# A third PSUM bank and a reordered VectorE stream in the first 117 units of a state-space recurrence

**Trace summary.** How to read it: one execution, slowest core, us unless ns; L and a number is a source line. 1 busy time by engine, 2 the same in 40 slices (tenths; PEclk the granted TensorE clock), 3 DMA queues, 4 the chain that set the end, 5 groups by cost and what they waited for, 6 DMA issues and landing times.

```text
span 3416.2 us, 42981 instructions
## 1 busy us (share of the span) xinstructions
PE 3114.9 (91%) x15139; PEld 2546.9 (75%) x15139; DVE 1826.1 (53%) x2476; ACT 1636.6 (48%) x2978; POOL 1370.1 (40%) x1367
## 2 busy tenths in 40 slices
PE   6455698999989899999999999999999999999998
PEld 3233577777777777788888888888888888888886
DVE  6699989898988986351331331322322313313345
ACT  7555576766767665362342432433423424324343
POOL 1087887878888786311111120121011111201224
PEclk8755799999999999999999999999999999999999
DMA  8859596886968775841230330422312303304355
GB/s 256 254 168 230 189 253 188 232 222 193 267 187 250 201 216 176 258 154 22 68 84 16 93 69 7 118 47 44 105 22 68 84 16 93 68 7 117 73 179 165
DMA packets 277801, 466.31 MB, mean 136 GB/s; under 512 B 31074, under 2 KB 106546, under 8 KB 277587
## 3 DMA queue, kind: packets, MB, share of 16 engines
q1 hardware_dynamic: 209104, 273.30, 27.5%
q0 software_dynamic: 66720, 189.87, 21.2%
q10 hardware_dynamic: 1762, 0.40, 0.1%
HBM read 366.33 MB, written 97.16 MB: 136 GB/s over the span
## 4 chain that ended last, share of the span: by engine, by line
PE 53%; DVE 2%; issue 2%; DMA 2%; ACT 1%; SPq 0%; POOL 0%; POOLq 0%; DVEq 0%; ACTq 0%
PE c_psH L1972 26%; PE c_psY L2013 25%; PE c_psT L1963 1%; DMA out<-d_y 1%; DMA raw<-in_w 1%; PE c_psY L2009 0%; DVE yst L1676 0%; DVE hl L1696 0%; ACT h L1429 0%; DVE hl L1701 0%; PE c_psT L2072 0%; DVE hh L1695 0%; DMA d_x1p<-x_d 0%; DVE wgt L1865 0%; ACT h L1431 0%
## 5 line engine op out<-in xcount | busy, mean ns | idle before, releaser
L1701 DVE TENSOR_TENSOR hl<-h,hh 128x512 fp32r<-128x512 f32 (+1 forms) x400 | 242.6, 607 | 1183.8 <-ACT hh L1433 1168.1
L1431 ACT ACTIVATE h<-c_psH,biases 128x512 f32<-128x512 f32 (+1 forms) x400 | 248.1, 620 | 1044.4 <-PE c_psH L1972 1016.3
L841 POOL TENSOR_TENSOR u<-dtxs,Bt 128x512 f32<-128x512 f32 x512 | 664.8, 1327 | 163.5 <-DVE b_psA L740 147.1
L740 DVE TENSOR_TENSOR_SCAN b_psA<-b_psA,b_few,u 128x512 f32<-128x512 f32 x512 | 657.0, 1283 | 61.1 <-ACT b_psA L608 59.5
L958 PE MATMUL b_psY<-ident,pr 128*128 128x128 f32 x2048 | 349.9, 310 | 206.4 <-DVE pr L747 188.2
L2013 PE MATMUL c_psY<-W2h,hh 128*128 128x512 f32 x1344 | 535.5, 398 | 2.1 <-DVE hl L1701 1.4
L2013 PE MATMUL c_psY<-W2l,hh 128*128 128x512 f32 x1344 | 525.7, 391 | 0.0
L2013 PE MATMUL c_psY<-W2h,hl 128*128 128x512 f32 x1344 | 524.6, 390 | 0.0
L1509 POOL DMA_INDIRECT xrow<-xt_d,slot_lists x80 | 84.7, 1059 | 1050.1 <-PE c_psT L1963 600.2
L958 PEld LDWEIGHTS b_psY<-ident,pr 128*128 128x128 f32 x2048 | 268.4, 158 | 291.3 <-DVE pr L747 238.9
L747 DVE TENSOR_TENSOR pr<-b_psA,Ct 128x512 f32<-128x512 f32 x512 | 354.3, 692 | 18.3 <-DMA Ct<-bc_d 0.5
(11 more groups left out here) (267 smaller groups left out, 5580.1 us busy)
## 6 DMA issues: line engine op xcount, KB each, us to landing
w<-ws_d POOLq DMA_DIRECT2D x224, 512.0 KB, 6.7
raw<-in_w SPq DMA_DIRECT2D x256, 256.0 KB, 2.8
Bt<-bc_d SPq DMA_DIRECT2D x64, 512.0 KB, 14.9
Ct<-bc_d SPq DMA_DIRECT2D x64, 512.0 KB, 19.1
xn<-in_x SPq DMA_DIRECT2D x8, 1024.0 KB, 6.4
xT_d<-xnT SPq DMA_DIRECT2D x8, 1024.0 KB, 8.5
dt_d<-a_dt SPq DMA_DIRECT2D x8, 1024.0 KB, 7.5
dtx_d<-a_dx SPq DMA_DIRECT2D x8, 1024.0 KB, 7.8
```

The lines of the kernel that those rows point to most:

```text
L740: nc.vector.tensor_tensor_scan(psA[q][:, :], psA[q][:, :], u[g % U_RING][:, :], carry[:, k:k + 1], ALU.mult, ALU.add).then_inc(s_h, 1)
L841: nc.gpsimd.tensor_tensor(u[g % U_RING][:, :], dtx[s % 2][:, :], Bt[n // TG][:, n % TG, :], ALU.mult)\
L1431: nc.scalar.activation(h32[:, 0:n * P], psH[j % 2][:, 0:n * P], ACT.Gelu, bias=b1[:, j - 1:j])
L1701: nc.vector.tensor_tensor(hl[j % 2][a], h32[a], hh[j % 2][a].bitcast(F32), ALU.subtract)\
```

**Old kernel.**

| what | value |
|---|---|
| time, median of 3 | 3421.21 us (3418.68 to 3423.66) |
| profiled execution: own time / span | 3417.97 us / 3416.2 us |
| TensorE busy, whole span | 3114.9 us (91%) |
| VectorE busy, whole span | 1826.1 us (53%) |
| ScalarE busy, whole span | 1636.6 us (48%) |
| GpSimd busy, whole span | 1370.1 us (40%) |
| scans, `recur` (L740) | 512, mean 1283 ns |
| weighings, `weigh` (L747) | 512, mean 692 ns |
| decays, `decay` (L608) | 512, mean 692 ns |
| first scan starts at | 173.62 us |

**Task.**

```python
def step(h, inp):                       # 4096 steps, h: 512 channels x 16 states
    dt_t, Bp_t, C_t, x_t = inp
    dA = jnp.exp(dt_t[..., None] * A)
    h = dA * h + (dt_t * x_t)[..., None] * Bp_t[:, None, :]
    y = jnp.einsum('bdn,bn->bd', h, C_t)
    return (h, y)
...
x = x + _layernorm(ssm(_layernorm(x)))  # ssm: the steps above, + x * D_skip
sh = gelu(xt @ sw1 + sb1) @ sw2 + sb2   # the shared expert, on every row
sh = sh + gelu(xt @ swd) @ swu
out = out + 0.2 * sh                    # out: the two chosen experts of each row
x = x + _layernorm(ffn(_layernorm(x)))
```

**Modification.** For units 0 to 116 the scans rotate over three banks: the two of `psA` and the first of the shared results, `psS[0]`. ScalarE issues the decay three units ahead instead of two. VectorE issues the scan of unit g + 1 ahead of the weighing of unit g, up to g = 117; from there on it is scan, weighing, scan, weighing over two banks, as before. TensorE's first write to the shared results waits in addition until `carry` has been copied from the lent bank.

```diff
+WIDE = 117
...
+        def bank(g):
+            if g < WIDE:
+                return (psA + psS[0:1])[g % 3]
+            return psA[(g - WIDE) % 2]
...
+            def keep(g):
+                k = g % NU
+                act.wait_ge(s_pd, g + 1)
+                nc.scalar.copy(carry[:, k:k + 1], bank(g)[:, CH - 1:CH]).then_inc(s_cd, 1)
+
             def decay(g):
-                s, n, old = g // NS, g % NS, g - 2
+                s, n, old = g // NS, g % NS, g - (3 if g < WIDE + 2 else 2)
                 if n == 0:
                     loaded(act, s)
+                if g == WIDE + 2:
+                    keep(old - 1)
                 if old >= 0:
-                    k = old % NU
-                    act.wait_ge(s_pd, old + 1)
-                    nc.scalar.copy(carry[:, k:k + 1], psA[g % 2][:, CH - 1:CH]).then_inc(s_cd, 1)
+                    keep(old)
                     act.wait_ge(s_cd, old + 1)
-                nc.scalar.activation(psA[g % 2][:, :], dts[s % 2][:, :], ACT.Exp,
+                nc.scalar.activation(bank(g)[:, :], dts[s % 2][:, :], ACT.Exp,
                                      scale=A_neg[:, s % DT, n:n + 1]).then_inc(s_dA, 1)
...
             decay(1)
+            decay(2)
...
-                if g + 2 < UNITS:
+                if g + 3 < WIDE + 2:
+                    decay(g + 3)
+                elif WIDE + 2 <= g + 2 < UNITS:
                     decay(g + 2)
...
             def recur(g):
-                k, q = g % NU, g % 2
+                k, a = g % NU, bank(g)
...
-                nc.vector.tensor_tensor_scan(psA[q][:, :], psA[q][:, :], u[g % U_RING][:, :],
+                nc.vector.tensor_tensor_scan(a[:, :], a[:, :], u[g % U_RING][:, :],
...
-                nc.vector.tensor_tensor(pr[g % PR_RING][:, :], psA[g % 2][:, :], C_of(g), ALU.mult)\
+                nc.vector.tensor_tensor(pr[g % PR_RING][:, :], bank(g)[:, :], C_of(g), ALU.mult)\
...
-                if g < UNITS:
-                    recur(g)
+                if g <= WIDE:
+                    if g == 0:
+                        recur(0)
+                    recur(g + 1)
+                    weigh(g)
+                elif g < UNITS:
+                    if g > WIDE + 1:
+                        recur(g)
                     weigh(g)
...
             def down(b, j):
                 if j == 0:
                     after(pe, s_yev, b * BT)
+                    if b == 0:
+                        pe.wait_ge(s_cd, WIDE)
```

**Forecast.** VectorE was taken to set the pace in the recurrence of the first chunk and a half. Savings of 12 us, less 3.6 for full DMA engines, plus 1 at unit 85, made some 9 us: 3412 us, range 3404 to 3420.

**After the run.** The edit hardly moved the run time (-0.28%).

The kernel takes 3407.61 us (median of 8 runs, 3405.92 to 3416.18), against 3418.61 us for the kernel before in 8 runs (3417.03 to 3423.66). The ratio is 0.9972 with a 95% interval of 0.9963 to 0.9981, so about 9.6 us less (6 to 13).

The account below looks back on a forecast made before the run.

Parts of the forecast that it names:

- The overlap: On VectorE, an unrelated scan between scan and weighing makes both joints overlap: 1.80 us a unit, saving 0.12 us.
- It removes no wait by itself: Third bank: ScalarE still gets about the same time from a weighing to the scan needing the bank, so no gain alone.
- The order needs the bank: VectorE's new order of scans and weighings is possible only because of the third bank; no size given.
- TensorE sets the pace from unit 101, so the gain there is slack: From about unit 101 shared blocks occupy TensorE, so VectorE's saving counts only for 101 units, 12 us.
- Full DMA engines take 3.6 us back, and 1 us comes from the wait at unit 85: Units 50 to 80: 3.6 us saved mostly becomes waits; unit 85: the 3.89 us wait may shrink about 1 us.
- The strongest way to the other side, 3424 us,: Scans don't overlap unrelated instructions, full DMA engines eat the 0.04 us gap, weighings reach TensorE late at pass ends: 3424 us.

**Why the prediction came out near, and which of its steps failed.**

The kernel became 9.6 us faster (ratio 0.9972, 0.9963 to 0.9981; medians 3418.61 and 3407.61 us). The forecast was 3412 us, some 9 us less, from a saving on VectorE, less what full DMA engines take back. The main cause is the one forecast. With the scan of the next unit put between a scan and its weighing, VectorE no longer finishes one instruction before it starts the one that reads its result, and a unit takes 1.777 us instead of 1.925. Of the 17.3 us that this is worth over 117 units, 7.7 are given back at the end of the first chunk, where the DMA engines are full. That the sum agreed is in part luck: the saving of a unit was put too small and the late units at nothing, the third bank was given no gain of its own, and against these the loss behind the DMA engines was put at less than half of what it was.

**The overlap: right, mis-sized.** The prediction took 1.20 + 0.60 us for a unit and 0.12 us for the saving, from how a scan overlapped the weighing ahead of it before. Measured are 1.19 + 0.59 us and a saving of 0.148 us, a quarter more. The baseline was part of the miss: 1.32 + 0.605 us is 1.925, not 1.92, and both joints came out 0.01 us shorter. The Trainium skill, "Vector Engine (DVE) Microarchitecture Reference", section "5.2 Measured stream behaviour on trn2", gives 1.0417 ns for a column and about 75 ns for an instruction, which makes an estimated 0.61 us for the weighing's 512 columns. The trace agrees: 0.59 to 0.61 us from the weighing's start to the next scan's, though the weighing's own record lasts 0.69 us.

**"It removes no wait by itself", said of the third bank: wrong.** With the bank and the decay three units ahead, but the old order on VectorE, the kernel took 3414.4 us, 4.4 us less than before (ratio 0.9987, 0.9978 to 0.9996). The prediction had counted the time from a weighing to the scan that needs its bank, which is no measure where ScalarE is held by something else. At the end of the first chunk ScalarE stands before a layer norm that waits for GpSimd, and the third bank lets it write one more decay ahead of that, so VectorE does one more unit before it has to wait. In all four kernels with the third bank and whole tables the scan of unit 86 starts 16.9 us behind GpSimd's first drive after the load of unit 80, in the kernel before 18.8 us: 1.93 us, whatever VectorE's order. A second wait, at unit 119 behind a burst of GELUs on ScalarE, is 2.99 us before and 1.72 us with the bank and the old order; with the new order it is 3.35 us, because the next scan takes its decay one weighing earlier. That is why bank and order don't add up in full: the second gain is used up, the first isn't. The remaining 0.9 us at unit 86 in the trace of the bank alone come from a load that landed that much earlier, and one trace can't tell whether the bank did that.

**The order needs the bank: right, with its price.** The new order on two banks took 3505 us, 86 us more than before: a unit of 2.82 us, with 0.95 us of waiting for the decay in each.

**TensorE sets the pace from unit 101, so the gain there is slack: wrong.** Counted from the first scan, the lead over the kernel before went on growing, from 8.4 us at unit 100 to 11.2 at unit 118, at about the same 0.148 us a unit, and it didn't vanish behind it: 10.4 us at units 120 to 128 and 10.3 at unit 160. The stretch cited for TensorE's pace, 600 to 750 us, lies a chunk and a half later and says nothing of the 385 to 425 us in question; besides, its row has VectorE at 136.44 us of 150, as busy as TensorE at 135.95, so it doesn't show which of the two sets the pace. Even so the late units bring little. The new order in units 86 to 117 saves 4.7 us, of which 2.3 to 2.4 are left at unit 128 in both pairs of kernels that differ by it; the rest goes to the longer wait at unit 119 (1.6 us) and to the step back into the old order (some 0.6 us). With the new order from unit 70 on the kernel took 3412.12 us, 2.3 us less than with the bank alone; with it in units 0 to 69 alone 3407.42 us, as much as the whole change within what the runs can tell.

**Full DMA engines take 3.6 us back, and 1 us comes from the wait at unit 85: right in kind, too small.** From unit 70 to unit 86 the lead fell from 11.9 to 6.6 us while 2.4 us were earned: 7.7 us lost. The waits there grew from 9.5 to 17.0 us. The cause is shown by taking the traffic away. With the sixteen loads of the second chunk's tables cut to 16 of 512 columns, the change was worth 19.5 us (3411.64 to 3392.18 us; 16.7 of it stood at unit 128) instead of 10, the longest wait between units 70 and 86 was 0.85 us, and the lead lost there was 0.6 us instead of 7.7. What goes through is set by one load, that of unit 80, for which ScalarE and GpSimd stand still. ScalarE's wait for it ended at 340.2 us in the kernel before, at 334.7 with the new order ahead of unit 70, and at 340.2 with the new order from unit 70 on. So the idea of the prediction, that the units inside the full stretch save nothing and those ahead of it keep their saving, is half right: what is earned inside is lost, but what was earned ahead is kept only as far as this load comes earlier. In the change that is 4.6 us of 11.9, counted from the first scan, and the bank's 1.93 us on top make the 6.55 us at unit 86. The larger part of the loss comes before the transfer starts. SyncE issues its transfers in order, and its queue was 18 us behind VectorE at this load in the kernel before and 24 us in the change, so 12.0 us of lead had become 6.2 at the issue; with the tables cut, the queue was 0.9 and 3.1 us behind. The wait at unit 85 shrank from 3.89 to 2.00 us (it now stands at unit 86), but not because GpSimd got a signal earlier: GpSimd itself stood 8.28 us for this load, and the layer norm started 15.3 us behind its first drive in both kernels.

The terms as they were measured, at unit 128 and counted from the first scan: 17.3 us earned, about 1 more in the weight splitting at unit 10 (3.4 us instead of 4.6), 7.7 lost in the full stretch, with the bank's 1.93 already counted against it, and some 0.4 in a longer wait at unit 119, which makes 10.2; the traces show 10.35.

**The strongest way to the other side, 3424 us,** needed a scan without overlap and weighings that hold up TensorE at pass ends. The first is refuted by the 1.19 us. Of the second nothing shows ahead of the full stretch: across the pass ends between units 32 and 64 the lead grows by an even 0.148 us a unit.

**What to carry to other kernels.**

Where one engine runs pairs of dependent instructions, put an independent one between them, and price it by the start-to-start times of a pair that already overlaps. Count what the reordering takes from the lead of the engine that feeds it: here it needed a third buffer, and at one of two waits (unit 119) it used up the very unit of lead that the buffer had given. And when the saving runs into a stretch in which the DMA engines are full, find the load on which the work behind it hangs, and look at when its queue issues it: only what brings that load forward goes through, here 4.6 us of 11.9, and making the units inside the stretch faster only makes the waits longer.

**What the runs showed of the hardware.**

A weighing whose own scan lies three instructions back starts 0.13 us sooner after the scan just ahead of it than one that reads that scan's result (1.19 against 1.32 us). In the second case it waits for the semaphore that the scan raises at its end; in the first its scan has long ended. The Trainium skill, "VectorE: DVE Perf Modes", section "The DRAIN you can't avoid", tells that chained instructions of this engine took the same time with a semaphore after each as with one after the last, and also that an instruction that isn't held starts before the one ahead has ended. The trace bears out the second: the weighing starts 1.19 us behind a scan of 1.30 us. The first isn't put to the test here, since every instruction raises its semaphore in both kernels; what costs the 0.13 us, 7% of a unit, is that the neighbour has to wait for the result of the one ahead.

In windows of 10 us the DMA share stood at 1.00 to 1.05 from 275 to 345 us in the kernel before, and at 0.92 to 1.09 from 265 to 335 us in the kernel after. In that stretch ScalarE stood 5.4 to 8.7 us for one load of 256 KB in five of the kernels, and SyncE's queue took up to 6.16 us to issue one table load of 512 KB (median 1.15 us for the C tables between 275 and 335 us), so that a load standing 12.0 us earlier in the program's course was issued only 6.2 us earlier.
